# A normalisation that makes its queries feature by row, with a scale from the norm of the score matrix

## What was changed

The normalisation makes the queries itself, in a pipeline of straight-line code with rings of three buffers. Their scale comes from the norm of the matrix M instead of the longest measured row of g: sqrt(129 times the sum of squares of M's first half), over 64. M is scaled once, and one fp32 product a chunk, with M as the stationary operand and the turned rows moving, gives the scaled queries feature by row. Their high halves are centred by a second product (fp16), squared, and summed over features by a third (bf16, a band of ones that puts chunk i on partition i), which gives the centred lengths for the guard of row_maxima. The inverse roots of the rows are computed at the end of the recurrence's program. scale_queries and g_rows are gone; the low half of the keys moves from DVE to POOL. row_maxima adds its maxima to the queries that are there. The expert bias is a product of fp32 ones with the fp32 bias. Semaphores are cleared at the start of the recurrence's SyncE part, so that numbers can be used again, and those that transfers raise are held for the whole kernel.

```diff
+        self.spent = []
...
+    def many(self, prefix, names, ctx):
+        return {n: self.sem(prefix + n, ctx) for n in names}
+    def once(self, prefix, names, ctx):
+        s = self.many(prefix, names, ctx)
+        self.spent += s.values()
+        return s
 
...
+            for spent in k.spent:
+                sp.sem_clear(spent)
...
             peeled(pool, STEPS_KERNEL, step)
+            for g in range(G):
+                invert_rows(k, x_stats, pool, g)
...
+    RING = 3
+    TARGET = 64.0
     with ExitStack() as ctx:
-        f = [k.sb(f"n_f{i}", [P, TPC, D], F32, ctx) for i in range(2)]
...
+        f = [k.sb(f"n_f{i}", [P, TPC, D], F32, ctx) for i in range(RING)]
+        f_t = [k.sb(f"n_f_t{i}", [P, TPC * P], F32, ctx) for i in range(RING)]
+        square = [k.sb(f"n_square{i}", [P, CHUNK], BF16, ctx) for i in range(2)]
+        m_square = k.sb("n_m_square", [P, D], F32, ctx)
+        m_length = k.sb("n_m_length", [P, 1], F32, ctx)
+        bound = k.sb("n_bound", [P, 2], F32, ctx)
+        m_scaled = k.sb("n_m_scaled", [P, D], F32, ctx)
+        center = k.sb("n_center", [P, P], F16, ctx)
+        band = k.sb("n_band", [P, 2 * CHUNKS], BF16, ctx)
+        top = k.sb("n_top", [P, 3], F32, ctx)
         f_sum = k.sb("n_f_sum", [P, 1], F32, ctx)
         f_sums = k.sb("n_f_sums", [P, P], F32, ctx)
-        p_ft = k.ps("n_p_ft", [P, TPC * P], ctx)
-        p_g = [k.ps(f"n_p_g{i}", [P, 2, TPC, D], ctx) for i in range(2)]
+        p_ft = [k.ps(f"n_p_ft{i}", [P, TPC * P], ctx) for i in range(2)]
+        p_q = [k.ps(f"n_p_q{i}", [P, CHUNK], ctx) for i in range(2)]
+        p_h = k.ps("n_p_h", [P, CHUNK], ctx)
+        p_top = k.ps("n_p_top", [P, CHUNK], ctx)
         p_sum = k.ps("n_p_sum", [P, 1], ctx)
         p_mean = k.ps("n_p_mean", [P, D + 1], ctx)
-        names = ("preset", "f_ready", "rows_hi", "rows_lo", "ft_ready", "ft_copied", "hi_ready", "lo_ready", "g_ready",
-                 "squared", "g_kept", "sum_ready", "sums_ready", "mean_ready")
...
-            for i in range(2):
...
+            def rows(i):
+                if i >= RING:
+                    dve.wait_ge(s["ft_ready"], i - RING + 1)
+                    dve.wait_ge(s["rows_lo"], i - RING + 1)
+                dve.wait_ge(x_stats["inverting"], 3 * i + 3)
+                for t in range(TPC):
+                    last = normalised(k, f[i % RING][:, t, 0:D - 1], i, t, D - 1)
+                last.then_inc(s["f_ready"], 1)
+            def queries_low(i):
+                dve.wait_ge(s["mov_hi"], i + 1)
+                nc.vector.tensor_tensor(k.mov_lo[:, chunk(i)], p_q[i % 2][:], k.mov_hi[:, chunk(i)], ALU.subtract)\
+                    .then_inc(s["mov_lo"], 1)
+            for i in range(RING):
+                last = nc.vector.memset(f[i][:, :, D - 1:D], 1.0)
+            last.then_inc(s["preset"], 1)
+            rows(0)
+            dve.wait_ge(s["m_summed"], 1)
+            nc.vector.tensor_scalar(bound[:, 0:1], p_mean[:, 0:1], float(D + 1), 1e-30, ALU.mult, ALU.max)\
+                .then_inc(s["scaling"], 1)
+            rows(1)
+            dve.wait_ge(s["rooted"], 1)
+            nc.vector.tensor_scalar(k.g_scale[:], bound[:, 1:2], TARGET, None, ALU.mult).then_inc(s["scaling"], 1)
+            nc.vector.tensor_scalar(k.g_unit[:], bound[:, 0:1], bound[:, 1:2], 1.0 / TARGET, ALU.mult, ALU.mult)\
+                .then_inc(s["scaling"], 1)
+            dve.wait_ge(s["scaling"], 3)
+            nc.vector.tensor_scalar(m_scaled[:], k.m_aug[:, D:2 * D], k.g_scale[:, 0:1], None, ALU.mult)\
+                .then_inc(s["scaling"], 1)
+            rows(2)
+            nc.vector.memset(band[:], 0.0).then_inc(s["preset"], 1)
+            dve.wait_ge(s["preset"], 3)
+            nc.vector.memset(band[:, CHUNKS:CHUNKS + 1], 1.0).then_inc(s["preset"], 1)
+            for i in range(CHUNKS):
+                queries_low(i)
+                if i + RING < CHUNKS:
+                    rows(i + RING)
 
             dve.wait_ge(s["sum_ready"], 1)
             nc.vector.tensor_copy(f_sum[:], p_sum[:]).then_inc(s["sums_ready"], 1)
             dve.wait_ge(s["sums_ready"], 1)
             nc.vector.tensor_scalar(f_sums[:], k.ones[:], f_sum[:, 0:1], None, ALU.mult).then_inc(s["sums_ready"], 1)
+            dve.wait_ge(s["tops_ready"], 1)
+            nc.vector.tensor_reduce(top[0:CHUNKS, 0:1], p_top[0:CHUNKS, :], AX.X, ALU.max).then_inc(s["scaling"], 1)
+            dve.wait_ge(s["scaling"], 5)
+            nc.vector.tensor_scalar(top[0:CHUNKS, 1:2], top[0:CHUNKS, 0:1], k.g_unit[0:CHUNKS, 0:1], k.g_unit[0:CHUNKS, 0:1],
+                                    ALU.mult, ALU.mult).then_inc(s["scaling"], 1)
+            dve.wait_ge(s["scaling"], 6)
+            nc.vector.tensor_scalar(top[0:CHUNKS, 2:3], top[0:CHUNKS, 1:2], S_MAX ** 2 / D, None, ALU.is_gt)\
+                .then_inc(s["scaling"], 1)
             dve.wait_ge(s["mean_ready"], 1)
             nc.vector.tensor_scalar(k.v_mean[:], p_mean[:, 0:D], 1.0 / N, None, ALU.mult)
+            dve.wait_ge(s["mean_ready"], 2)
+            nc.vector.tensor_scalar(k.wide_scores[:], p_sum[:], 0.5, None, ALU.is_gt)
 
         @block.gpsimd
         def _(pool):
-            invert_rows(k, x_stats, pool, 0)
...
+            nc.gpsimd.tensor_copy(center[:], k.center[:]).then_inc(s["preset"], 1)
+            pool.wait_ge(s["scaling"], 1)
+            nc.gpsimd.tensor_tensor(bound[:, 1:2], bound[:, 0:1], k.minus_half[:, 0:1], ALU.pow).then_inc(s["rooted"], 1)
+            for i in range(CHUNKS):
                 pool.wait_ge(s["rows_hi"], i + 1)
-                nc.gpsimd.tensor_tensor(k.row_lo[:, ds(TPC * i, TPC), 0:D - 1], f[b][:, :, 0:D - 1],
...
+                nc.gpsimd.tensor_tensor(k.row_lo[:, TPC * i:TPC * i + TPC, 0:D - 1], f[i % RING][:, :, 0:D - 1],
+                                        k.row_hi[:, TPC * i:TPC * i + TPC, 0:D - 1], ALU.subtract).then_inc(s["rows_lo"], 1)
+                pool.wait_ge(s["sta_hi"], i + 1)
+                nc.gpsimd.tensor_tensor(k.sta_lo[:, chunk(i)], f_t[i % RING][:], k.sta_hi[:, chunk(i)], ALU.subtract)\
+                    .then_inc(s["sta_lo"], 1)
 
         @block.scalar
         def _(act):
-            def slot(i, b):
-                if has(i, 0):
+            nc.scalar.activation(m_square[:], k.m_aug[:, 0:D], ACT.Square, accum_out=m_length[:, 0:1]).then_inc(s["m_measured"], 1)
+            for i in range(CHUNKS + 2):
+                if i < CHUNKS:
                     act.wait_ge(s["ft_ready"], i + 1)
-                    if past(i, 2):
...
+                    if i >= RING:
+                        act.wait_ge(s["q_ready"], i - RING + 1)
+                        act.wait_ge(s["sta_lo"], i - RING + 1)
+                    nc.scalar.copy(f_t[i % RING][:], p_ft[i % 2][:]).then_inc(s["ft_copied"], 1)
+                    nc.scalar.copy(k.sta_hi[:, chunk(i)], p_ft[i % 2][:]).then_inc(s["sta_hi"], 1)
+                    nc.scalar.copy(k.row_hi[:, TPC * i:TPC * i + TPC, 0:D - 1], f[i % RING][:, :, 0:D - 1]).then_inc(s["rows_hi"], 1)
+                if 0 <= i - 1 < CHUNKS:
+                    act.wait_ge(s["q_ready"], i)
+                    nc.scalar.copy(k.mov_hi[:, chunk(i - 1)], p_q[(i - 1) % 2][:]).then_inc(s["mov_hi"], 1)
+                if 0 <= i - 2 < CHUNKS:
+                    act.wait_ge(s["centred"], i - 1)
+                    if i - 2 >= 2:
+                        act.wait_ge(s["top_step"], i - 3)
+                    nc.scalar.activation(square[i % 2][:], p_h[:], ACT.Square).then_inc(s["squared"], 1)
 
         @block.tensor
         def _(pe):
+            pe.wait_ge(s["m_measured"], 1)
+            nc.tensor.matmul(p_mean[:, 0:1], k.ones[:], m_length[:, 0:1], start=True, stop=True).then_inc(s["m_summed"], 1)
             pe.wait_ge(s["preset"], 2)
 
-            def slot(i, b):
-                if has(i, 0):
+            def tops(i):
+                pe.wait_ge(s["squared"], i + 1)
+                pe.wait_ge(s["preset"], 4)
+                last = nc.tensor.matmul(p_top[0:CHUNKS, :], band[:, CHUNKS - i:2 * CHUNKS - i], square[i % 2][:],
+                                        start=(i == 0), stop=(i == CHUNKS - 1))
+                if i == CHUNKS - 1:
+                    last.then_inc(s["tops_ready"], 1)
+                else:
+                    last.then_inc(s["top_step"], 1)
+            for i in range(CHUNKS + 3):
+                if i < CHUNKS:
                     pe.wait_ge(s["f_ready"], i + 1)
-                    if past(i, 1):
-                        pe.wait_ge(s["hi_ready"], i)
+                    if i >= 2:
+                        pe.wait_ge(s["sta_hi"], i - 1)
                     for t in range(TPC):
-                        last = nc.tensor.transpose(p_ft[:, P * t:P * t + P], f[b][:, t, :], k.ident[:])
+                        last = nc.tensor.transpose(p_ft[i % 2][:, P * t:P * t + P], f[i % RING][:, t, :], k.ident[:])
                     last.then_inc(s["ft_ready"], 1)
-                if has(i, 1):
...
```

(115 more changed lines are left out.)

95 lines of the change are left out of this document (9 added, 86 removed).

## The program it belongs to

```python
x = x + gnn0(layernorm(x), adj)        # cosine attention under a 4096 x 4096 mask
x = x + ffn0(layernorm(x))             # 30 steps of tanh, silu, layernorm, 128x128 product
x = x + gnn1(layernorm(x), adj)
x = x + experts(layernorm(x))          # one of 8 experts for each row

def gnn1(x, adj):
    q, k, v = x @ Wq.T + bq, x @ Wk.T + bk, x @ Wv.T + bv
    scores = where(adj > 0, q @ k.T / sqrt(128), -9e15)
    return elu(softmax(scores) @ v)

def experts(x):                        # W1: 128 x 512, Wg: 512 x 8, Wd[e]: 512 x 128
    H = gelu(x @ W1 + b1)
    probs = softmax(H @ Wg + bg)
    e = argmax(probs)
    return probs[e] * (H @ Wd[e] + bd[e])
```

## The kernel as it stood

| | |
|---|---|
| time, median of 3 runs | 1491.76 us (1489.18 to 1499.67) |
| the profiled execution | 1487.03 us, span 1485.2 us |
| PE busy | 1322.9 us, 89% |
| DVE, ACT, POOL busy | 1276.3, 1117.0, 790.5 us |
| first second-normalisation instruction (DVE memset) | 879.27 us |
| last instruction of scale_queries (DVE) | 929.30 us, for 0.69 us |

### One profiled run, no edit

The page is one execution under the profiler, slowest core; times in us unless marked ns, Lnnn a source line. Parts: engine busy times, 40 slices in busy tenths (PEclk is TensorE's granted clock), DMA queues, the critical chain, the costliest instruction groups (busy, mean ns, idle before and its releaser), DMA issues. The chain is left out here.

```text
span 1485.2 us, 28525 instructions
## 1 busy us (share of the span) xinstructions
PE 1322.9 (89%) x7995; PEld 844.6 (57%) x7995; DVE 1276.3 (86%) x2255; ACT 1117.0 (75%) x1784; POOL 790.5 (53%) x1035
## 2 busy tenths in 40 slices
PE   5599999999968999999999966899999999699596
PEld 4344444444426888888888865344444444277374
DVE  6789999999979999999999975789999999756263
ACT  6477777777738999999999945787878878474473
POOL 4144554454537999999999963123332333226154
PEclk9799999999988999999999988999999999887898
DMA  6045555545519960000000020455555555002330
GB/s 253 1 170 198 187 185 195 186 181 198 198 47 335 335 206 0 0 0 0 0 0 0 0 114 1 144 196 199 197 177 193 196 198 198 1 26 77 95 100 23
DMA packets 64680, 185.95 MB, mean 125 GB/s; under 512 B 4190, under 2 KB 46434, under 8 KB 48116
## 3 DMA queue, kind: packets, MB, share of 16 engines
q1 hardware_dynamic: 61236, 178.40, 35.0%
q0 software_dynamic: 2816, 6.37, 1.2%
q10 hardware_dynamic: 576, 0.53, 0.1%
HBM read 144.71 MB, written 41.09 MB: 125 GB/s over the span
## 5 line engine op out<-in xcount | busy, mean ns | idle before, releaser
L907 PEld LDWEIGHTS r_p_y<-w_ffn,r_z_t 128*128 128x128 f32 x1920 | 255.1, 194 | 6.3
L907 PE MATMUL r_p_y<-w_ffn,r_z_t 128*128 128x128 f32 x1920 | 254.9, 276 | 0.0
L1017 POOL TENSOR_TENSOR r_stat<-r_stat,minus_half 128x4 f32<-128x4 f32 x240 | 242.1, 1009 | 18.8
L554 POOL TENSOR_TENSOR b_lo<-b_prob,b_hi 128x1024 f16<-128x1024 f32 x32 | 79.9, 2498 | 257.7 <-ACT b_hi L525 257.7
L598 DVE SCALAR_TENSOR_TENSOR b_prob<-b_adj,b_prob 128x1024 f32<-128x1024 int32 x128 | 188.2, 1474 | 25.1 <-ACT b_prob L518 24.8
L598 DVE SCALAR_TENSOR_TENSOR a_prob<-a_adj,a_prob 128x1024 f32<-128x1024 int32 x128 | 182.2, 1423 | 19.1 <-ACT a_prob L518 19.0
L518 ACT ACTIVATE b_prob<-b_p_s,shift,g_unit 128x1024 f32<-128x1024 f32 x128 | 154.1, 1204 | 52.9 <-PE b_p_s L454 52.7
L518 ACT ACTIVATE a_prob<-a_p_s 128x1024 f32<-128x1024 f32 x128 | 131.0, 1023 | 72.6 <-PE a_p_s L454 72.6
L976 DVE BATCH_NORM_STATS2 r_parts<-r_z 128x6 f32<-128x256 f32 x480 | 181.9, 421 | 1.3 <-ACT r_z L931 1.3
L554 POOL TENSOR_TENSOR a_lo<-a_prob,a_hi 128x1024 f16<-128x1024 f32 x32 | 81.6, 2549 | 180.7 <-ACT a_hi L525 180.7
L969 DVE SCALAR_TENSOR_TENSOR r_h<-r_tanh,r_p_y 128x512 f32<-128x512 f32 x240 | 164.3, 684 | 4.8 <-ACT r_tanh L927 2.2
(11 more groups left out here) (297 smaller groups left out, 3048.9 us busy)
## 6 DMA issues: line engine op xcount, KB each, us to landing
a_adj<-in_adj_t SPq DMA_DIRECT2D x64, 1024.0 KB, 4.8
b_adj<-in_adj_t SPq DMA_DIRECT2D x64, 1024.0 KB, 4.8
sorted_rows<-blank SPq DMA_DIRECT2D x7, 4160.0 KB, 32.7
e_got<-sorted_rows SPq DMA_DIRECT2D x36, 130.0 KB, 2.1
sorted_rows<-blank SPq DMA_DIRECT2D x1, 4290.0 KB, 34.5
x_rows<-in_x SPq DMA_DIRECT2D x4, 512.0 KB, 7.1
wd_raw<-in_wd SPq DMA_DIRECT2D x1, 2048.0 KB
late<-in_late SPq DMA_DIRECT2D x1, 756.0 KB
```

The source lines that it names most:

```text
L554: nc.gpsimd.tensor_tensor(lo[POOL_STEP][:], prob[POOL_STEP][:], hi[POOL_STEP][:], ALU.subtract).then_inc(s["lo_pool_ready"], 1)
L907: last = nc.tensor.matmul(out[:, D * t:D * t + D], z_t[g % R][:, P * t:P * t + P], k.w_ffn[:], start=False, stop=(t == TPC - 1), skip_grou ...
L1017: nc.gpsimd.tensor_tensor(stat[g][:, 1, :], stat[g][:, 0, :], k.minus_half[:], ALU.pow)\
```

## Timing with the edit

The edit saved 0.72% of the run time.

| | before | changed |
|---|---|---|
| time, median of 7 runs | 1489.18 us (1484.20 to 1499.67) | 1478.55 us (1475.16 to 1482.16) |
| ratio | | 0.9928, 95% interval 0.9904 to 0.9953 |
| the profiled execution | 1487.03 us, span 1485.2 us | 1482.16 us, span 1480.3 us |

A forecast was written before the change was run, and what follows sets the result against it. No engine was taken as busy throughout where the change acts; the serial query program lay on the path. From 1491.8 us, 20 gained there, 6 given back at the bias, 1 gained from its preparation: 1477 us, between 1469 and 1486.

The forecast's parts named there:

- a serial program behind the pipeline: Behind the normalisation: reduce and query pass, from 913.3 to 930.0 us on the path, removed; program end about 20 us earlier.
- the end at 910: End of the normalisation's program: 907 to 914, say 910 us, against 930.0 before, about 20 us gained.
- slightly less time per chunk: Normalisation's chunk pipeline: it must hold the query work, with PE and ACT loads about unchanged; slightly less time per chunk.
- 3 us of guard: Behind the last chunk of the normalisation: reduce, two scalars, matmul and compare, about 3 us.
- an exchange of work: Chunk pipeline: POOL gains the low half of the keys and loses the inverse roots; no separate time given.
- the start hardly moves: Start of the normalisation: inverse roots still follow the last statistics, so it hardly moves; no number given.
- the fp32 bias: Experts' bias matmul on PE: 0.11 to 0.2 us more, forty times; 4 to 8, say 6 us given back.
- the preparation on DVE: Expert bias preparation on DVE, about 5 us: was hidden, so dropping it gains 0 to 1 us.
- The fear that straight-line code would starve PE: Chunk pipeline during four adjacency transfers: copies serialise at 5 us a chunk, program ends near 926; slower kernel, chance 0.04.

## Looking back

### Why the prediction was right

1478.55 us lies in the range of 1469 to 1486 and within 2 us of the 1477 forecast. The direction and the main cause held. That the number came so close is in part luck: the prediction saw a gain of 15 us from 1491.8, and it was 10.6 from 1489.2, so 2.6 us of the closeness are the other starting time, and inside the sum two errors cancel in part. It gave a gain of over 1% a chance of 0.5 and one of within 1% 0.46; the gain was 0.7%.

**The main cause: a serial program behind the pipeline is gone.** Before, the normalisation's chunk loop was followed by a program that reduced the longest query length over the partitions, scaled all queries, turned them and split them. It held the path for 16.7 us (913.3 to 930.0), and attention could start only behind it: its table load came 1.8 us later. After, that load comes 1.9 us behind the normalisation's last operation. From the first row scaling to the last operation the stage takes 34.0 us instead of 49.2. With the reduce alone left out of the old kernel, the serial part took 11.6 us instead of 16.7: about a third of its price was the reduce (recorded 6.2 us behind the end of the program before it), and two thirds the pass over the queries.

**Wrong: the end at 910.** The prediction had "slightly less time per chunk", 3 us of guard (the test whether row_maxima has to run) and the end of the program at 910. That is 29 us from the first row scaling, 26 of them for the chunk loop, and no row was added up to these 26. The loop hardly got shorter: 30.4 us before, from the first row scaling to the last copy of g, and 30.1 after, to the last low half of the queries. With what follows the loop it took 32.5 us before and 34.0 after. The missed step: the change gave POOL the low half of the keys for the inverse roots, and the prediction counted that as an exchange of work. POOL then works almost without a gap for 6.7 and 4.7 us, and a row scaling on DVE that meets it waits for the end of a POOL instruction. Four scalings of 0.34 us took 4.24 and 3.75 us, and PE waited 3.05 and 2.7 us for them. With the key half back on DVE the longest scaling fell from 1300 to 346 ns, the 32 scalings together from 17.4 to 10.9 us, the stage to 27.6 us and the time to 1470.57 us. So without that move the stage fits in the 29 us that the prediction allowed. With the key half still on POOL but POOL's instructions half as wide, the longest scaling was 740 ns and the stage 29.0 us, with more POOL time than before; the scalings together still took 16.4 us, but PE waited 3.1 us for them instead of 6.1. The Trainium skill states, on the page SBUF — State Buffer, section "SBUF: two separate sides", that VectorE and GpSimd share one pair of ports under an "exclusive lock", held for a whole instruction, when the VectorE operation is in a mode that uses two ports or has two inputs in SBUF. These three runs agree, with one scaling per POOL instruction of 1.15 us. That the port is what they wait for no run here shows by itself; that the wait lasts to the end of the POOL instruction is shown.

**Wrong: "the start hardly moves".** The inverse roots went to the end of the recurrence, where a program ends with its slowest engine. POOL needs 1.64 us for the roots of a chunk and DVE delivers one each 1.38 us, so POOL ended 3.45 us behind DVE, and the first row scaling came 4.0 us behind the last statistics instead of 1.9: 2.1 us lost. With the roots back in the normalisation, and the key half on DVE, the distance was 2.15 us, but the stage behind it was 5.4 us longer: DVE waited 2.3 us for the second chunk's roots, and the scalings took 3.3 us more beside POOL. So the move as such paid in the trace, by 3.5 us; in the time it doesn't show (1470.31 us with the roots back, 1470.57 without).

**The guard** was put at 3 us and took 3.9 (914.9 to 918.8).

**Wrong in size: the fp32 bias, 4 to 8 us, taken as 6.** It costs about 1.3 us: the experts' stage is 98.9 us with it and 97.7 with bf16 put back, 98.6 to 99.0 in four profiles with fp32 and 97.4 to 97.7 in three with bf16. The step to the next product grew from 0.11 to 0.32 us, by the most that was forecast for it (0.2). But the fp16 products behind it then came closer together, and a tile's thirteen took 1.14 us instead of 1.08. The prediction added the price of one instruction to a stream whose pace wasn't set by its matmuls alone. It then called the preparation on DVE hidden, which held: the stage it stood in goes with its granted clock (107 to 116 us at 0.84 to 0.76) and is as long with the preparation as without it at the same clock.

The sum as it came out: serial program -16.7, pipeline and guard +1.5, start +2.1, change of program +0.2, bias +1.3, together -11.6 against -10.6 measured. The last microsecond is not assigned; the stages ahead of the normalisation ended 1.9 us later in the new profile, and attention was 0.9 us shorter. The prediction had -20 + 6 - 1: about 7 us too much gained at the normalisation, and about 5 too much given back at the bias.

The fear that straight-line code would starve PE while adjacency arrives didn't come true: with the key half on DVE the stage ran in 27.6 us through the same transfers.

### What to carry to other kernels

A pass that stands alone between two pipelines is priced by its whole length, the start of its reduce included; a bound known beforehand lets its work go into the pipeline. When work moves to POOL, ask not how long POOL is busy but what DVE does in those moments. Leaving the work on DVE, if DVE has room, was worth most here (27.6 us instead of 34.0); shorter POOL instructions were worth less (29.0), as they spread the waits more than they took them away. A work item put at the end of a program delays the next one if its engine is the last to finish, and an instruction made slower costs what the stream around it can't absorb, which a start-to-start reading of a whole group shows and the instruction's own duration doesn't.

### What the hardware showed unexpectedly

- DVE scalings of 0.34 us took up to 1.3 us beside unbroken POOL work, each ending 0.08 us behind a POOL instruction of 1.15 us, and up to 0.74 us when those were half as wide. Halving them left the sum almost as it was (16.4 us against 17.4 for 32 scalings) and took half of PE's waits away. The stretched time is recorded as busy, so DVE looked busier (7.8 of 10 us) with less to do.
- The reduce over partitions is recorded with 0.38 us but starts 6.2 us behind the last result before it; a plain POOL copy in its place starts after 0.3 us. The cost stands in the idle column alone. Whether POOL works unrecorded in that time or waits, no run shows.
- The same code with PE busy for 48 of 50 us ran with a mean granted clock of 0.76 in one execution and 0.87 in another. Over the whole stage it was 0.76 and 0.84, and the stage took 116.2 and 107.4 us for the same 569 products. Two single profiles can so differ in one stage by nearly as much as this change gained.
